# Four propagation layers over one adjacency matrix: row sums laid out as 128 partitions x 256 nodes, and a row product of half as many matmuls

**Profiler page.** One profiled execution on the slowest core, in us unless ns is written; L12 is line 12 of the kernel. 1 busy time (PEld: TensorE's weight loads), 2 busy tenths in 40 slices (PEclk: granted clock), 3 DMA queues, 4 the chain that ended last, 5 costly groups with the idle time before them and its releaser, 6 DMA issues.

```text
span 2515.3 us, 20176 instructions
## 1 busy us (share of the span) xinstructions
PE 2478.4 (99%) x7872; PEld 1088.2 (43%) x7872; DVE 1002.7 (40%) x1888; ACT 127.6 (5%) x222; POOL 53.4 (2%) x86
## 2 busy tenths in 40 slices
PE   6999999999999999999999999999999999999999
PEld 2334444344444554444444444444444444444444
DVE  7745445444433211010058776877421100006212
ACT  1000000000001211010000000000000000000000
POOL 1000000000000000000000000000000000000000
PEclk9999999999999999999999999999999999999999
DMA  9999989899896677878878878887899999999996
GB/s 389 421 398 368 356 334 365 334 347 334 329 349 226 235 258 275 286 275 291 291 288 308 322 273 301 305 305 269 293 373 362 363 364 351 360 368 366 363 395 264
DMA packets 117791, 820.61 MB, mean 326 GB/s; under 512 B 13505, under 2 KB 17985, under 8 KB 18497
## 3 DMA queue, kind: packets, MB, share of 16 engines
q1 hardware_dynamic: 113904, 814.79, 85.9%
q10 hardware_dynamic: 3024, 2.43, 0.3%
q0 software_dynamic: 768, 2.10, 0.3%
HBM read 817.17 MB, written 2.10 MB: 326 GB/s over the span
## 4 chain that ended last, share of the span: by engine, by line
PE 96%; DVE 2%; DMA 1%; SPq 0%; issue 0%; ACT 0%; DVEq 0%; ACTq 0%
PE double_acc L566 54%; PE single_acc L542 14%; PE spare L566 12%; PE spare L542 8%; PE natural L611 4%; PE natural L616 3%; PE spare L627 1%; PE spare L590 1%; DMA resid<-in_x 1%; DMA ring<-in_adj 1%; DVE centred L714 0%; SPq L499 0%; DVE stats L702 0%; DVE deg_part L744 0%; DVE deg_part L743 0%
## 5 line engine op out<-in xcount | busy, mean ns | idle before, releaser
L566 PE MATMUL double_acc<-ring,operand 128*128 128x512 f32 x3144 | 1377.7, 596 | 2.1 <-DVE operand L834 1.2
L566 PEld LDWEIGHTS double_acc<-ring,operand 128*128 128x128 f32 x3144 | 590.3, 190 | 735.1 <-issue 727.8
L542 PE MATMUL single_acc<-ring,operand 128*64 128x512 f32 x1504 | 358.5, 614 | 26.6 <-DVE operand L728 23.3
L778 DVE TENSOR_TENSOR sums<-double_acc,sums 64x512 f32<-64x512 f32 x60 | 41.3, 689 | 756.6 <-PE double_acc L566 756.4
L566 PE MATMUL spare<-ring,operand 128*128 128x512 f32 x672 | 299.5, 598 | 0.0
L744 DVE TENSOR_TENSOR deg_part<-deg_part,ring 128x1024 f32<-128x1024 f32 x214 | 262.1, 1225 | 7.3
L743 DVE TENSOR_TENSOR deg_part<-deg_part,ring 128x1024 f32<-128x1024 f32 x214 | 261.5, 1222 | 5.3
L790 DVE TENSOR_TENSOR partial<-spare,partial 128x512 f32<-128x512 f32 x115 | 79.5, 691 | 394.9 <-PE spare L566 246.9
L542 PEld LDWEIGHTS single_acc<-ring,operand 128*64 128x64 f32 x1504 | 100.5, 139 | 239.6 <-issue 208.0
L566 PEld LDWEIGHTS spare<-ring,operand 128*128 128x128 f32 x672 | 124.6, 190 | 166.0 <-issue 166.0
L542 PE MATMUL spare<-ring,operand 128*64 128x512 f32 x728 | 164.3, 601 | 1.0 <-DVE partial L790 1.0
(11 more groups left out here) (53 smaller groups left out, 572.8 us busy)
## 6 DMA issues: line engine op xcount, KB each, us to landing
ring<-in_adj SPq DMA_DIRECT2D x756, 1024.0 KB, 6.1
held<-in_adj SPq DMA_DIRECT2D x17, 1024.0 KB, 8.9
resid<-in_x SPq DMA_DIRECT2D x16, 128.0 KB, 15.5
kept<-in_adj SPq DMA_DIRECT2D x2, 1024.0 KB, 8.7
for_layer<-in_u POOLq DMA_DIRECT2D x16, 128.0 KB, 2.5
out_rows<-for_layer ACTq DMA_DIRECT2D x16, 128.0 KB, 5.3
w_both_sb<-in_w_both ACTq DMA_DIRECT2D x1, 160.0 KB, 3.0
w_own_sb<-in_w_own ACTq DMA_DIRECT2D x1, 64.0 KB, 3.2
```

The costliest lines, as they stand in the source:

```text
L542: last = nc.tensor.matmul(acc[half_of(t % 2), :], operand[:, b.j * TPB + t, half_of(b.row.half)], stream[:, t, :], start=b.first and t < 2 ...
L566: last = nc.tensor.matmul(acc[:, :], operand[:, b.j * TPB + t, :], stream[:, t, :], start=b.first and t == 0, stop=b.last and t == TPB - 1)
L778: nc.vector.tensor_tensor(to, got[own, :], to, ALU.add).then_inc(sums_ready, 1)
```

**Old kernel.**

| | before |
|---|---|
| time, median of 3 runs | 2517.81 us (2514.95 to 2521.81) |
| span of the profiled execution | 2515.3 us |
| TensorE matmul busy | 2478.4 us (99%) |
| TensorE weight load busy | 1088.2 us (43%) |
| VectorE / ScalarE / GpSimd busy | 1002.7 / 127.6 / 53.4 us |
| bytes moved, mean rate | 820.61 MB, 326 GB/s |
| chain that ended last | TensorE 96%, VectorE 2%, DMA 1% |

**Task.**

```python
def L0(h, adj, W):                       # two hops
    for k in range(2):
        agg = adj @ h
        h = tanh(concatenate([agg, h], axis=1) @ W[k])
    return h
def L1(h, adj, weight, bias): return adj @ (h @ weight) + bias
def L2(h, adj, u):            return adj @ (h * (u >= 0.1) / 0.9)
def L3(h, adj, W):
    neigh = adj @ h / (sum(adj, axis=1) + 1.0)
    return concatenate([h, neigh], axis=-1) @ W.T
x = x + L0(relu(layernorm(x)), adj, L0_gnn_W)
x = x + L1(relu(layernorm(x)), adj, weight, bias)
x = x + L2(relu(layernorm(x)), adj, u)
x = x + L3(relu(layernorm(x)), adj, L3_gnn_W)
```

**Change tried.** A narrow matmul of 512 nodes becomes two of 256 with the same weights, one for each column half: all sums of nodes 0 to 255 stand in partitions 0 to 63, those of nodes 256 to 511 in 64 to 127. `partial`, `sums` and `own_t` follow that layout, each sweep in a half of its own. The row product holds its 64 x 64 weights twice on the diagonal of a 128 x 128 matrix, and one matmul with 128 columns gives 2 x 128 nodes. The first write to a `partial` row copies instead of adding, so it isn't cleared.

```diff
@@ one_product (narrow) @@
                 for t in range(TPB):
-                    last = nc.tensor.matmul(
-                        acc[half_of(t % 2), :], operand[:, b.j * TPB + t, half_of(b.row.half)], stream[:, t, :],
-                        start=b.first and t < 2, stop=b.last and t >= 2)
+                    for h in range(2):
+                        last = nc.tensor.matmul(
+                            acc[half_of(h), 0:HALF], operand[:, b.j * TPB + t, half_of(b.row.half)],
+                            stream[:, t, nodes_of(h)], start=b.first and t == 0, stop=b.last and t == TPB - 1)
@@ post @@
-                for t in range(TPB):
-                    cut = slice(t * P, (t + 1) * P)
+                to = acc[:, :].rearrange("p (w h k f) -> p w k h f", w=2, h=2, k=2)
+                for k in range(2):
+                    cut = slice(k * P, (k + 1) * P)
                     last = nc.tensor.matmul(
-                        acc[:, t * F:(t + 1) * F], sums[:, row.r % 2, cut], w_both_sb[:, row.sweep - 1, :],
-                        start=True, stop=not mixed)
+                        to[:, 0, k], sums[:, row.r % 2, cut],
+                        w_both_sb[:, row.sweep - 1, :].rearrange("p (h f) -> p h f", h=2), start=True, stop=not mixed)
                     if row.own:
-                        to = (t + (0 if mixed else TPB)) * F
                         last = nc.tensor.matmul(
-                            acc[:, to:to + F], own_t[half_of(row.half), row.r % 2, cut],
-                            w_own_sb[half_of(row.half), row.sweep // SWEEPS, :], start=not mixed, stop=True)
+                            to[:, 0 if mixed else 1, k], own_t[:, row.r % 2, cut],
+                            w_own_sb[:, OWN_WEIGHTS[row.sweep], :].rearrange("p (h f) -> p h f", h=2),
+                            start=not mixed, stop=True)
@@ gpsimd @@
-            pool.memset(partial[:, :, :], 0.0).then_inc(cleared, 1)
+            pool.memset(w_both_sb[:, :, :], 0.0).then_inc(weights_cleared, 1)
+            pool.memset(w_own_sb[:, :, :], 0.0).then_inc(weights_cleared, 1)
...
-                    pool.memset(partial[rows, row.i, :], 0.0).then_inc(cleared, 1)
@@ scalar: six loads of weight halves after those clears, instead of two @@
+            act.wait_ge(weights_cleared, 2)
+            for h in range(2):
+                part = half_of(h)
+                act.dma_start(w_both_sb[part, :, half_of(h)], w_both[part]).then_inc(consts_loaded, 16)
...
-                    nc.scalar.copy(partial[other, row.i, :], double_acc[slot][other, :]).then_inc(partial_saved, 1)
+                    for h in range(2):
+                        last = nc.scalar.copy(partial[half_of(h), row.i, 1 - row.half, :], double_acc[slot][other, nodes_of(h)])
+                    last.then_inc(partial_saved, 1)
@@ vector, take_doubles (and take_both, for early blocks, with four additions) @@
-                got, to = double_acc[row.r % 2], sums[own, row.r % 2, :]
-                nc.vector.tensor_tensor(to, got[own, :], to, ALU.add).then_inc(sums_ready, 1)
+                got = double_acc[row.r % 2]
+                for h in range(2):
+                    to = sums[half_of(h), row.r % 2, :]
+                    last = nc.vector.tensor_tensor(to, got[own, nodes_of(h)], to, ALU.add)
+                last.then_inc(sums_ready, 1)
```

More of the change, by code:

```diff
@@ L41 @@
 TPB = BLOCK // P
+HALF = BLOCK // 2
 NT = N // P
@@ L64 @@
 WITH_OWN_OPERAND = (1, 2, 5)
+OWN_WEIGHTS = {1: 0, 5: 1, 2: 2}
+CONSTS = 9
 class Row:
@@ L117, in early @@
         blocks(ROW_OF[1, i], js, "early")
-        plan.append(("added", ROW_OF[1, i]))
+        plan.append(("added_both", ROW_OF[1, i]))
     def row_of(row, post_at, hoisted=False):
@@ L268 @@
 BLOCKS = [block for what, block in PLAN if what == "block"]
-ADDED = [row for what, row in PLAN if what == "added"]
+ADDED = [row for what, row in PLAN if what in ("added", "added_both")]
 DEGREE_BLOCKS = [
@@ L348, in kinds_with_banks, with make_begun @@
     for what, of in PLAN:
-        if what in ("added", "turn", "degree"):
-            found.append((what, counts.get(what, 0)))
-            counts[what] = counts.get(what, 0) + 1
+        kind = "added" if what == "added_both" else what
+        if kind in ("added", "turn", "degree"):
+            found.append((kind, counts.get(kind, 0)))
+            counts[kind] = counts.get(kind, 0) + 1
     return found
 SPARE_USES = kinds_with_banks()
+def make_begun():
+    begun, fresh, held_over, count = set(), set(), {}, 0
+    for what, of in PLAN:
+        if what in ("added", "added_both"):
+            for sweep in (1, 2) if what == "added_both" else (of.sweep,):
+                if (sweep, of.i) not in begun:
+                    fresh.add(("added", count, sweep))
+                begun.add((sweep, of.i))
+            count += 1
+        elif what == "doubles":
+            if (of.sweep + 1, of.i) not in begun:
+                fresh.add(("doubles", of.r, of.sweep + 1))
+            begun.add((of.sweep + 1, of.i))
+        elif what == "first":
+            held_over[of.r] = (of.sweep, of.i) in begun
+    return fresh, held_over
+FRESH, HELD_OVER = make_begun()
 def gnn_kernel(nc, adj, x, w_both, w_own, bias, u, identity, ones, out):
@@ L378, in gnn_kernel @@
         operand = sb("operand", [P, NT, 2 * F])
-        partial = sb("partial", [P, NB, BLOCK])
+        partial = sb("partial", [P, NB, 2, HALF])
         resid = sb("resid", [P, NT, F])
-        w_both_sb = sb("w_both_sb", [P, SWEEPS, F])
-        w_own_sb = sb("w_own_sb", [P, 2, F])
+        w_both_sb = sb("w_both_sb", [P, SWEEPS, 2 * F])
+        w_own_sb = sb("w_own_sb", [P, 3, 2 * F])
         bias_sb = sb("bias_sb", [P, F])
@@ L385, in gnn_kernel @@
         ones_sb = sb("ones_sb", [P, 1])
-        sums = sb("sums", [P, 2, BLOCK])
-        own_t = sb("own_t", [P, 2, BLOCK])
+        sums = sb("sums", [P, 2, HALF])
+        own_t = sb("own_t", [P, 2, HALF])
         deg_part = sb("deg_part", [P, 2, 2 * BLOCK])
@@ L442, in gnn_kernel @@
         cleared = sem("cleared")
+        weights_cleared = sem("weights_cleared")
         def data_of(b):
@@ L464, in wait_partial @@
             if row.sweep == 1:
-                wait_ge(cleared, 1)
                 return
@@ L469, in wait_partial @@
                 wait_saved(wait_ge, before.r)
-            wait_ge(cleared, before.r + 3)
         def wait_operand(wait_ge, sweep, j):
@@ L485, in half_of, with nodes_of @@
             return slice(half * F, (half + 1) * F)
+        def nodes_of(half):
+            return slice(half * HALF, (half + 1) * HALF)
         block = ctx.enter_context(nc.Block())
@@ L587, in turn @@
                 acc = next_spare()
-                wait_new(cleared, 2)
+                wait_new(cleared, 1)
                 for t in range(TPB):
@@ L628, in degree @@
                 last.then_inc(deg_summed, 1)
-            wait_new(consts_loaded, 16 * 5)
+            wait_new(consts_loaded, 16 * CONSTS)
             for what, of in PLAN:
@@ L643, in _ @@
         def _(act):
-            for to, of in ((w_both_sb, w_both), (w_own_sb, w_own), (bias_sb, bias), (ident, identity), (ones_sb, ones)):
+            act.wait_ge(weights_cleared, 2)
+            for h in range(2):
+                part = half_of(h)
+                act.dma_start(w_both_sb[part, :, half_of(h)], w_both[part]).then_inc(consts_loaded, 16)
+                act.dma_start(w_own_sb[part, 0:2, half_of(h)], w_own[0:F]).then_inc(consts_loaded, 16)
+                act.dma_start(w_own_sb[part, 2, half_of(h)], w_own[F:P, 0]).then_inc(consts_loaded, 16)
+            for to, of in ((bias_sb, bias), (ident, identity), (ones_sb, ones)):
                 act.dma_start(to[:], of[:]).then_inc(consts_loaded, 16)
@@ L666, in _ @@
                     other = half_of(1 - row.half)
-                    nc.scalar.copy(partial[other, row.i, :], double_acc[slot][other, :]).then_inc(partial_saved, 1)
+                    for h in range(2):
+                        last = nc.scalar.copy(partial[half_of(h), row.i, 1 - row.half, :], double_acc[slot][other, nodes_of(h)])
+                    last.then_inc(partial_saved, 1)
                 elif what == "turn":
                     act.wait_ge(turned, rows_with_own(row.r))
+                    use = SPARE_USES.index(("turn", rows_with_own(row.r) - 1))
                     own = half_of(row.half)
-                    use = SPARE_USES.index(("turn", rows_with_own(row.r) - 1))
-                    nc.scalar.copy(own_t[own, slot, :], spare[use % 2][own, :]).then_inc(own_ready, 1)
+                    for h in range(2):
+                        last = nc.scalar.copy(own_t[half_of(h), slot, :], spare[use % 2][own, nodes_of(h)])
+                    last.then_inc(own_ready, 1)
                 elif what == "post":
@@ L750, in add_degrees, with add_to @@
                     dve.wait_ge(deg_folded, folds[0])
+            def add_to(to, got, fresh):
+                if fresh:
```

(44 more changed lines are left out.)

**Predicted.** TensorE was taken to set the time almost everywhere. The terms 2518 - 90 (row product) + 20 (narrow blocks) - 2 (start) + 10 (adjacency waits) gave about 2456 us; the prediction was 2458 us, range 2415 to 2515 us.

**After the run.** Run time went down by 4.0%.

The changed kernel took 2418.66 us, the median of four runs (2417.15 to 2419.03), beside 2516.95 us before (four runs, 2514.95 to 2521.81): a ratio of 0.960, with a 95% interval of 0.9577 to 0.9624. That is 98 us less.

A forecast was written before the change was run, and what follows sets the result against it.

The forecast's parts named there:

- most of such an instruction is its weight load, and halving the instructions should nearly halve the time: Row product: 512 instructions of 128 columns at 179 to 234 ns make 92 to 120 us instead of 198.2, about 90 saved.
- narrow blocks, plus 20 us: Narrow blocks on ring data: doubled 256-column instructions still hide their weight loads; 9 ns allowed per new pair, plus 20 us.
- The strongest way to the other side: Narrow blocks: 0.05 us of loads shows in each of 2,232 new pairs, 112 us, ending near 2540; slower overall 0.19.
- the start, 2 us earlier: Start of the kernel: fewer full-width clears let it begin about 2 us earlier.
- part of the gain becomes waits for the adjacency: Late in the run, DMA share 0.95 at 365 GB/s: a faster TensorE may wait for the adjacency, about 10 us.

**Why the prediction was right in direction, and where its largest step failed.**

The prediction was 2458 us, 2415 to 2515 us; measured were 2418.66 us. It forecast 60 us of gain and 98 came, near the lower end of its range. The forecast rested on fewer weight loads in the row product, and only part of the gain came from there. Of the 39 us between forecast and result, by an estimate from the terms below, some 20 are a price of the narrow blocks that did not appear, 10 are a row product that saved more than its term, and 10 go with the clock of TensorE, which the sum did not have.

**The main cause.** The row product got cheaper, by half as many instructions and by one form of weights for all of them. That of a row with own operand (whose own features are multiplied too) fell from 2.81 to 0.99 us of TensorE's path (medians), that of the other rows from 0.84 to 0.45 us: 48 and 32 rows, 161.8 us to 61.9 us. Two parts of the change do this, and each was measured by itself, in a kernel whose values are not the reference's: the one with half the count leaves the odd node tiles out, the one with a single form adds a term. Halving the instruction count alone, in the kernel before, gained 80 us (2438.72 us). Giving all the instructions one form alone, 128 partitions instead of 64 and 128 by turns, gained 63 us (2459.22 us), and merely sorting them by form, with no instruction saved, gained 55 us (2467.85 us). The two overlap: together they give 98 us and not 143. By starts the overlap is 19 us of the row product's path (72 us for the count alone and 47 us for the form alone, but 100 us together), because half as many instructions also take fewer turns. Of the other 26 us some 16 go with the clock, whose falls (told below) either part alone already ends: the wide and narrow ring matmuls are busy for 12.6 us less with half the count, 13.5 us less with one form, and 10.5 us less in the changed kernel.

**Failed: "most of such an instruction is its weight load, and halving the instructions should nearly halve the time".** For instructions of one form this holds: eight in 0.84 us are 105 ns each with 64 columns, and four in 0.45 us are 112 ns each with 128, so twice the columns are nearly free. The Trainium skill's page "TensorE: Matmul & The Clock Gate", section "LDWEIGHTS (loading the stationary operand)", puts a load at its columns divided by 1.2, an estimate of 107 ns for 128 columns; the 105 ns agree, as steps from one instruction to the next (a load's own record lasts 190 ns on average, and successive records overlap). But in 48 of 80 rows the weight load was not the price. There 16 instructions took 2.81 us, 176 ns each, and the same 16 in one form 1.83 us, 114 ns each. The missing 0.98 us is the turn from 128-partition to 64-partition weights and back: seven changes in each such row, 0.14 us each, which also stand between the starts of two weight loads (medians: 0.256 us at a change of form, 0.112 us from one operand to the other where all have one form). The Trainium skill's page "TensorEngine Tiling (Array Packing)", section "Key Properties", states that changing the tiling mode drains TensorE. The traces agree that a change costs time, though they do not show the drain itself: the sorted order has one such change between the two forms and took 1.97 us (median), 0.14 us more than one form alone. With half the count and turns kept, three changes cost 0.58 us, 0.19 us each.

**Why the step was misread.** The prediction divided the busy time of each group by its count, 179 and 218 ns, and took this for the step from one instruction to the next, as the section on the time and profile before says. That holds for a group that stands by itself. The groups of sums and own operand alternate, and each group's busy time covers part of the other's. The higher 218 ns was the trace's hint that something other than a full weight load was being paid, and it was passed over. The term came out at 90 us saved, against 100 us by starts: near in size, for a reason that was half wrong, which is luck: the halved count alone shortens the path by 72 us. A slip stands in the term as well, without weight: 179 plus 52 ns are 231, not 234.

**Right in kind, too dear: narrow blocks, plus 20 us.** Each narrow matmul was cut into two of half the columns, and two loads of 64 columns were to fit beneath a stream of half the length, at 9 ns for each new pair. In the changed kernel the narrow groups on ring data are busy for 518.9 us, against 522.8 before, and the split alone, put into the kernel before, cost 6 us, of which about 3 us are left at an equal granted clock. The strongest way to the other side, 112 us of exposed loads, did not occur.

**Missed in sign, nearly without effect: the start, 2 us earlier.** TensorE started 7.6 us later, at 21.64 instead of 14.05 us, since it waited for the last of nine constant loads. It cost nearly nothing: with the constants first it started at 10.89 us, then waited 11.4 us more for operand tiles, in 11 waits, and the kernel took 2418.10 us. The first row is paced by its operand tiles.

**Right: part of the gain becomes waits for the adjacency.** The prediction put it at 10 us. The narrow matmuls' waits for the ring, into which the adjacency is loaded, rose from 3.2 to 14.8 us. The kernel before has them in its first 92 us alone; in the changed kernel 10.4 us of them stand behind 2320 us. Windows at the end of the changed kernel (stretch, busy us by engine, PEclk, DMA share, GB/s):

```profile
2300.00:2340.00 40.00, 37.43 (x332) 24.63 (x330) 6.84 (x24) 2.85 (x8) 0.00 (x0) 1.00 1.02 423
2340.00:2380.00 40.00, 35.26 (x300) 22.03 (x298) 6.42 (x23) 2.92 (x8) 0.00 (x0) 1.00 1.01 421
2380.00:2400.00 20.00, 17.48 (x151) 10.96 (x149) 3.42 (x12) 1.46 (x4) 0.00 (x0) 1.00 1.02 422
```

The same stretch of the changed kernel with its row product in 64 columns again (2459.68 us):

```profile
2342.00:2382.00 40.00, 40.00 (x363) 28.56 (x362) 6.83 (x24) 2.83 (x8) 0.00 (x0) 1.00 1.01 422
2382.00:2422.00 40.00, 39.18 (x352) 27.79 (x350) 6.41 (x23) 2.92 (x8) 0.00 (x0) 1.00 1.02 422
```

The DMA moves 421 to 423 GB/s in both, with a share of 1.01 to 1.02; a faster TensorE only waits there. This fits the difference of these two kernels: their row products differ by 48 x 0.84 + 32 x 0.39 = 52.8 us of path, their waits for the ring by 8.6 us (14.8 and 6.2), their times by 41.0 us.

**Not foreseen: the clock.** The mean granted clock was 0.993 before and 1.000 after. Windows of the kernel before, around the end of the row product of a row with own operand, which ran from 474.12 to 477.03 us:

```profile
474.00:477.00 3.00, 3.00 (x18) 2.37 (x16) 2.90 (x4) 0.00 (x0) 0.00 (x0) 1.00 0.89 344
477.00:478.00 1.00, 1.00 (x5) 0.34 (x6) 1.00 (x1) 0.39 (x1) 0.00 (x0) 0.88 0.72 262
478.00:481.00 3.00, 3.00 (x8) 0.76 (x5) 0.03 (x1) 0.00 (x0) 0.00 (x0) 0.50 0.58 246
```

Right behind the row product the clock falls to 0.50, its level of 1.2 GHz, and the next narrow block takes 3.01 us; blocks of its kind at 2.4 GHz took 1.94 us. The trace of the kernel before has ten such falls, each right behind a row product with own operand, and in the changed kernel there is none. A mean clock of 0.993 over 2515 us is an estimated 18 us of TensorE's work lost, and the executions of the kernel before vary with it: from 2512.32 us at a mean clock of 0.994 to 2530.06 us at 0.988. With one form alone the row product's path shrank by 48 x 0.98 = 47 us, while the kernel gained 59 to 63 us in the two kernels that had it without the halved count. The rest shows in matmuls that one of them leaves as they were: with one form put into the kernel before, the wide and narrow ring matmuls are busy for 2186.5 us instead of 2200.0, 13.5 us less at a mean clock of 0.999. Why the clock falls behind row products of 2.8 us and hardly behind those of 1.8 us stays open, as no run varied that length alone.

**What to carry to other kernels.**

Small matmuls on a TensorE-bound path should share one weight form: where a 64-partition weight and a 128-partition weight take turns, sort them by form or fill the smaller one up to 128 partitions, with zeros in the weights, before anything else is rebuilt. Here a reorder alone gave 55 us, beside 98 us for the whole change. Read the price of short instructions from start to start in the timeline, not from a group's busy time divided by its count, and treat a group that is dearer than its neighbour with larger weights as a question.

**What the runs showed of the hardware that was not expected.**

- Eight row-product instructions with 128-partition weights took 1.04 us and eight with 64-partition weights 1.03 us when each stood together; 16 that took turns in twos took 2.91 us. A weight load behind one of the other form started 0.256 us after it; where both operands had one form it was 0.112 us (medians).
- A row product of 128 columns with the same number of weight columns cost 112 ns per instruction, one of 64 columns 105 ns.
- The granted clock fell to 0.50 right behind a row product of 2.91 us in which the profile shows TensorE busy throughout (3.00 of 3.00 us). Where the row product of such a row took 1.83 us or less the mean granted clock was 0.999 to 1.000, and at 1.97 us 0.998 to 0.999.
- At the end of the changed kernel the adjacency arrived at 421 to 423 GB/s while TensorE waited for it, and at 422 GB/s with the longer row products of 64 columns, where TensorE hardly waited.
